# Cross-attention and FFN kernel: order of the last slots, place of two output weights, and last tiles in halves

## What was changed

Six edits, all of them about the last slots:

1. In slot 127 ScalarE takes the probabilities' cast, the exponentials and the cast of `pV` first and the exchange of query halves (the rope of the last head) after them.
2. The late two of the four output weights of the last group (h = 2, 3) are loaded and split in slot 125 in place of slot 128, into the buffers of the value weights.
3. In slot 129 VectorE takes the ffn statistics of tile 8 after the mask and the maximum of the softmax, its normalising after the low part of the probabilities, and `out_low` last.
4. The last `project_o` (pair 127) runs as two column halves of 256, each with its own add and `bn_stats`.
5. The products of the ffn run as four high, then four low, in place of alternating; for tile 14 the high ones precede the transposes of tile 15.
6. The last ffn tile is taken, added and stored in two halves.

```diff
+LAST = HALVES * GROUPS - 1
...
-        out += [((8 * G + 3, 8 * G + 4, 8 * G + 8, 8 * G + 8)[h] if G else 5 + h, "o", G, h) for h in range(4)]
+        late = 8 * G + 8 if G < LAST else 8 * G + 5
+        out += [((8 * G + 3, 8 * G + 4, late, late)[h] if G else 5 + h, "o", G, h) for h in range(4)]
...
+                if o_late(a, b):
+                    return *o_place(a, b), o_half(UR, b), wo[4 * g + b], d_u[b - 2], LAST // 2 + 2
...
+                    if kind == "o" and o_late(a, b):
+                        sp.wait_ge(e_vp, v_count(STEPS - 3, 3))
...
             def store(f):
                 sp.wait_ge(v_fa, f + 1)
+                if f == 15:
+                    sp.dma_start(out[f][:, 0:256], acc[:, 7, 0:256]).then_inc(d_out[7], 16)
+                    sp.wait_ge(v_fa, f + 2)
+                    sp.dma_start(out[f][:, 256:512], acc[:, 7, 256:512]).then_inc(d_out[7], 16)
+                    return
...
+            def ffn_high(f):
...
+                for c, dst in ffn_halves(f):
+                    for k in range(4):
+                        pe.matmul(dst, FH[f_place(f)][:, k], W4[:, k, c], start=k == 0, stop=False)
+            def ffn_low(f):
+                pe.wait_ge(v_fl, f + 1)
+                for c, dst in ffn_halves(f):
+                    for k in range(4):
+                        made = pe.matmul(dst, FL[f_place(f)][:, k], W4[:, k, c], start=False, stop=k == 3)
+                    made.then_inc(e_fm, 1)
...
+                if m == PAIRS - 1:
+                    pe.wait_ge(v_pn, PAIRS)
+                    for i in range(2):
+                        c, dst = last_half(pO, pS, i)
+                        for h, (oh, ol) in enumerate(O):
+                            pe.matmul(dst, AH[:, m % 2, h], oh[:, c], start=h == 0, stop=False)
+                            pe.matmul(dst, AH[:, m % 2, h], ol[:, c], start=False, stop=False)
+                            made = pe.matmul(dst, AL[:, m % 2, h], oh[:, c], start=False, stop=h == 3)
+                        made.then_inc(e_op, 1)
+                    return
...
+                if is_last(n - 1) and FFN_AT[n - 1] >= 14:
+                    ffn_high(FFN_AT[n - 1])
                 if n in FFN_AT:
                     turn_f(FFN_AT[n])
                 if is_last(n - 1):
-                    ffn(FFN_AT[n - 1])
+                    if FFN_AT[n - 1] < 14:
+                        ffn_high(FFN_AT[n - 1])
+                    ffn_low(FFN_AT[n - 1])
...
-                if n == PAIRS - 1:
-                    exchange(n)
                 if 0 <= m - 1 < PAIRS:
                     ...
                         act.copy(PS[ROWS[i], i, :], pT[ROWS[i], 0:256]).then_inc(a_ph, 1)
...
                         made = act.activation(v4[:, a], v4[:, a], ACT.Exp, bias=nmx[:, a:a + 1],
                                               accum_out=rsum[:, a:a + 1])
                     made.then_inc(a_ex, 1)
+                if n == PAIRS - 1:
+                    out_high(m - 2)
+                    exchange(n)
                 if 0 <= m - 1 < PAIRS:
                     ...
                         act.copy(PS[ROWS[1 - i], i, :], PS[ROWS[i], i, :].bitcast(F32)).then_inc(a_px, 1)
...
+            def last_sums():
+                for i in range(2):
+                    c, src = last_half(pO, pS, i)
+                    dve.wait_ge(e_op, PAIRS + i)
+                    dve.tensor_tensor(acc[:, 7, c], src, acc[:, 7, c], ALU.add).then_inc(v_ac, 1)
+                    dve.wait_ge(v_ac, PAIRS + i)
+                    made = dve.bn_stats(amax[:, 6 * i:6 * i + 6], acc[:, 7, c])
...
-                if n in FFN_AT:
+                if n in FFN_AT and FFN_AT[n] not in (8, 15):
                     statistics("f", FFN_AT[n])
...
                     dve.tensor_reduce(nmx, v.rearrange("p (a k) -> p a k", a=4), AX.X, ALU.max,
                                       negate=True).then_inc(v_mx, 1)
+                if n in FFN_AT and FFN_AT[n] == 8:
+                    statistics("f", 8)
...
+                if n in FFN_AT and FFN_AT[n] == 8:
+                    normalise("f", 8)
-                if 0 <= m - 2 < PAIRS and n > PAIRS:
+                if 0 <= m - 2 < PAIRS and n > PAIRS + 1:
                     out_low(m - 2)
```

More of the change, by code:

```diff
@@ L253, in lo_made, with o_late, o_half, o_place @@
             return (v_lo if lo_on_dve(i) else g_lo), lo_count(i)
+        def o_late(G, h):
+            return G == LAST and h >= 2
+        def o_half(a, h):
+            return a.rearrange("p k t -> p (k t)")[:, 512 * h - 1024:512 * h - 512]
+        def o_place(G, h):
+            if o_late(G, h):
+                return o_half(UH, h), o_half(UL, h)
+            r = (4 * G + h) % WO_RING
+            return OH[:, r], OL[:, r]
         def weight(kind, a, b):
@@ L266, in weight @@
                 i = 4 * a + b
+                if o_late(a, b):
+                    return *o_place(a, b), o_half(UR, b), wo[4 * g + b], d_u[b - 2], LAST // 2 + 2
                 r = i % WO_RING
-                return OH[:, r], OL[:, r], OR[:, r], wo[4 * g + b], d_o[r], i // WO_RING + 1
+                return *o_place(a, b), OR[:, r], wo[4 * g + b], d_o[r], i // WO_RING + 1
             j = 4 * (a % 2) + b
@@ L337, in mask_at, with last_half, ffn_halves @@
             return n - 3 if 0 <= n - 3 < 8 else n - (HALF - 2) + 8 if 0 <= n - (HALF - 2) < 8 else None
+        def last_half(first, second, i):
+            c = slice(256 * i, 256 * i + 256)
+            return c, (first, second)[i][:, c]
+        def ffn_halves(f):
+            p = proj[:, BANK["m", f], :]
+            return [last_half(p, pT, i) for i in range(2)] if f == 15 else [(slice(0, 512), p)]
         block = ctx.enter_context(nc.Block())
@@ L353, in load_stream @@
                         sp.wait_ge(e_vp, v_count(2 * (a - a % 2) - 3, 3))
-                    if kind == "o" and 4 * a + b >= WO_RING:
+                    if kind == "o" and o_late(a, b):
+                        sp.wait_ge(e_vp, v_count(STEPS - 3, 3))
+                    elif kind == "o" and 4 * a + b >= WO_RING:
                         before = 4 * a + b - WO_RING
@@ L420, in _ @@
             for j in range(8):
-                sp.wait_ge(d_out[j], 32)
+                sp.wait_ge(d_out[j], 32 if j < 7 else 48)
         @block.tensor
@@ L465, in turn_rope @@
                 made.then_inc(e_ct, 1)
+            def ffn_high(f):
+                b = bank(("m", f))
+                pe.wait_ge(a_fh, f + 1)
+                if f == 15:
+                    pe.wait_ge(v_pl, 2 * PAIRS)
+                for c, dst in ffn_halves(f):
[7 more added lines that the diff above has]
+                    made.then_inc(e_fm, 1)
             def ffn(f):
-                b = bank(("m", f))
-                pe.wait_ge(v_fl, f + 1)
                 if f == 0:
                     pe.wait_ge(a_w4, 8)
[L472 to L476, removed]
+                ffn_high(f)
+                ffn_low(f)
             def project_q(n):
@@ L553, in project_o @@
                 G = m // 8
-                rs = [(4 * G + h) % WO_RING for h in range(4)]
+                O = [o_place(G, h) for h in range(4)]
                 pe.wait_ge(v_al, m + 1)
@@ L557, in project_o @@
                     pe.wait_ge(v_ac, m)
-                if m % 8:
[L559 to L563, removed]
+                if m == PAIRS - 1:
[8 more added lines that the diff above has]
+                    return
+                if m % 8:
+                    for h, (oh, ol) in enumerate(O):
+                        pe.matmul(pO[:, :], AH[:, m % 2, h], oh, start=h == 0, stop=False)
+                        pe.matmul(pO[:, :], AH[:, m % 2, h], ol, start=False, stop=False)
+                        made = pe.matmul(pO[:, :], AL[:, m % 2, h], oh, start=False, stop=h == 3)
                         if m % 8 == 7 and h == 1:
@@ L567, in project_o @@
                     return
-                for h in range(4):
+                for h, (oh, _) in enumerate(O):
                     pe.wait_ge(a_hi, PLACE["o", G, h] + 1)
                     for a in (AH, AL):
-                        pe.matmul(pO[:, :], a[:, m % 2, h], OH[:, rs[h]], start=h == 0 and a is AH, stop=False)
-                for h in range(4):
+                        pe.matmul(pO[:, :], a[:, m % 2, h], oh, start=h == 0 and a is AH, stop=False)
+                for h, (_, ol) in enumerate(O):
                     pe.wait_ge(*lo_made(PLACE["o", G, h]))
-                    made = pe.matmul(pO[:, :], AH[:, m % 2, h], OL[:, rs[h]], start=False, stop=h == 3)
+                    made = pe.matmul(pO[:, :], AH[:, m % 2, h], ol, start=False, stop=h == 3)
                 made.then_inc(e_op, 1)
@@ L741, in _ @@
                         act.copy(PS[ROWS[1 - i], i, :], PS[ROWS[i], i, :].bitcast(F32)).then_inc(a_px, 1)
-                if 0 <= m - 2 < PAIRS and n <= PAIRS:
+                if 0 <= m - 2 < PAIRS and n <= PAIRS + 1 and n != PAIRS - 1:
                     out_high(m - 2)
@@ L765, in statistics @@
```

(27 more changed lines are left out.)

## What the kernel has to compute

```
x = x + attention(layernorm(x), ctx, ctx, pos, mask, Wq, Wk, Wv, Wo)
    q, k, v = (layernorm(x) @ Wq), (ctx @ Wk), (ctx @ Wv);  q, k rotated by position (rope)
    attn = softmax(where(mask == 0, -1e9, q @ k.T / sqrt(128)));  (attn @ v) @ Wo
x = x + (layernorm(x) @ quantize_mxfp4(W, block=32) + bias)
```

## The kernel as it stood

| what | value |
|---|---|
| time, median of 3 runs (range) | 1162.4 us (1160.86 to 1162.91) |
| profiled execution: time / span | 1160.84 us / 1158.9 us |
| PE busy | 1134.3 us (98%) |
| DVE, ACT, POOL busy | 818.8, 763.1, 636.7 us (71%, 66%, 55%) |
| PE in the chain that ended last | 88% |
| PE clock granted, every slice | 0.9 or more of full speed |
| PE busy from 1102.2 to 1115.0 us | 10.15 of 12.8 us |
| PE busy from 1121.5 to 1134.5 us | 13.00 of 13.0 us |
| PE busy from 1145.3 us to the end | 9.35 of 13.6 us |

### Its profile

How to read it: one execution, slowest core, us unless ns; L and a number is a source line. 1 busy time by engine, 2 the same in 40 slices (tenths; PEclk the granted TensorE clock), 3 DMA queues, 4 the chain that set the end, 5 groups by cost and what they waited for, 6 DMA issues and landing times.

```text
span 1158.9 us, 19640 instructions
## 1 busy us (share of the span) xinstructions
PE 1134.3 (98%) x6320; PEld 974.1 (84%) x6320; DVE 818.8 (71%) x1744; ACT 763.1 (66%) x2297; POOL 636.7 (55%) x524
## 2 busy tenths in 40 slices
PE   5999999999999999999999999999999999999998
PEld 3788888888888888888888788888888888888875
DVE  7777777777777877678887756666666666666687
ACT  4576766667776766778765557676766677666663
POOL 6864644455453664569665455554654445554432
PEclk9999999999999999999999999999999999999999
DMA  7210201112110111134112121010201112020001
GB/s 231 86 55 33 92 15 33 60 42 64 28 56 24 57 49 38 57 100 134 53 51 82 64 84 55 28 56 19 82 4 35 47 37 64 20 64 1 2 28 64
DMA packets 51604, 63.47 MB, mean 55 GB/s; under 512 B 8752, under 2 KB 27312, under 8 KB 51504
## 3 DMA queue, kind: packets, MB, share of 16 engines
q1 hardware_dynamic: 50592, 59.86, 16.6%
q0 software_dynamic: 768, 2.10, 0.6%
q10 hardware_dynamic: 144, 0.26, 0.1%
HBM read 58.01 MB, written 4.19 MB: 54 GB/s over the span
## 4 chain that ended last, share of the span: by engine, by line
PE 88%; POOL 4%; issue 4%; DVE 3%; ACT 1%; DMA 0%; POOLq 0%; DVEq 0%; ACTq 0%
PE proj L430 14%; PE proj L429 14%; PE proj L431 14%; PE pS L518 9%; PE pO L561 8%; PE pO L562 8%; PE pO L563 8%; PE pV L548 2%; PE pV L549 2%; PE pT L531 2%; PE pO L571 2%; PE pO L574 1%; POOL tiny L1013 1%; PE proj L443 1%; POOL acc L1035 1%
## 5 line engine op out<-in xcount | busy, mean ns | idle before, releaser
L726 ACT CAST PS<-pT 64x256 fp32r<-64x256 f32 x256 | 93.9, 367 | 297.7 <-PE pV L549 293.9
L1042 POOL TENSOR_TENSOR t<-t,SIN 128x512 f32<-128x512 f32 x128 | 165.2, 1291 | 191.0 <-ACT t L693 190.6
L429 PE MATMUL proj<-XH,QH 128*128 128x512 f32 x512 | 202.0, 395 | 1.5 <-DVE XL L783 1.5
L431 PE MATMUL proj<-XH,QL 128*128 128x512 f32 x512 | 200.4, 391 | 0.0
L430 PE MATMUL proj<-XL,QH 128*128 128x512 f32 x512 | 200.2, 391 | 0.0
L561 PE MATMUL pO<-OH,AH 128*128 128x512 f32 x448 | 177.9, 397 | 0.0
L562 PE MATMUL pO<-OL,AH 128*128 128x512 f32 x448 | 175.4, 391 | 0.0
L563 PE MATMUL pO<-OH,AL 128*128 128x512 f32 x448 | 174.6, 390 | 0.0
L1047 POOL TENSOR_TENSOR qT<-qT,t 128x512 f32<-128x512 f32 x128 | 165.4, 1292 | 10.0
L825 DVE TENSOR_TENSOR qT<-proj,COS 128x512 f32<-128x512 f32 x128 | 88.4, 690 | 96.0 <-PE proj L431 57.3
L735 ACT ACTIVATE pS<-pS,tiny 128x64 f32<-128x64 f32 x512 | 143.1, 279 | 12.1 <-DVE tiny L966 7.7
(11 more groups left out here) (142 smaller groups left out, 2548.7 us busy)
## 6 DMA issues: line engine op xcount, KB each, us to landing
QR<-wq SPq DMA_DIRECT2D x64, 256.0 KB, 2.6
OR<-wo SPq DMA_DIRECT2D x64, 256.0 KB, 3.0
CR<-ctxT SPq DMA_DIRECT2D x16, 256.0 KB, 4.4
KR<-wk SPq DMA_DIRECT2D x16, 256.0 KB
UR<-wv SPq DMA_DIRECT2D x16, 256.0 KB, 3.7
out<-acc SPq DMA_DIRECT2D x16, 256.0 KB, 2.0
acc<-x SPq DMA_DIRECT2D x15, 256.0 KB, 3.0
rawx<-x SPq DMA_DIRECT2D x8, 256.0 KB, 3.0
```

The source lines that it names most:

```text
L429: pe.matmul(dst, lh, rh, start=k == 0, stop=False)
L431: made = pe.matmul(dst, ll, rh, start=False, stop=k == last)
L1042: pool.tensor_tensor(t[:, :], t[:, :], SIN[:, 512 * (s % 2):512 * (s % 2) + 512], ALU.mult).then_inc(g_qs, 1)
```

## Timing with the edit

About level: a run takes 0.27% less time than it did.

| what | before | after |
|---|---|---|
| time, median of 15 runs each (range) | 1162.52 us (1160.86 to 1163.99) | 1159.01 us (1158.7 to 1160.71) |
| ratio after / before, 95% interval | | 0.9973 (0.9966 to 0.9981) |
| profiled execution: time / span | 1160.84 / 1158.9 us | 1159.31 / 1157.1 us |

The medians are 3.5 us apart and the ratio says 3.1 us (2.2 to 4.0). Executions of one kernel fall in steps about 1.4 us apart (1160.9, 1162.4 and 1163.9 us before the change), so a median moves with how many of them fall in each step; the fastest executions are 2.2 us apart (1160.86 and 1158.70 us). No trace was taken in a higher step. The device time is also longer than the span, by 1.9 us before and 2.2 us after, so a gain inside the span does not reach the time whole.

A forecast was written before the change was run, and what follows sets the result against it. TensorE was taken to bound the kernel up to slot 127, with waits for the softmax from slot 128. 2.3 us before the last output projection plus 1.5 us at the end gave 1162.4 - 3.8 = 1158.6 us, range 1156.4 to 1160.8.

The forecast's parts named there:

- the first exponentials would start 0.85 us sooner: Slot 127: exponentials taken before the exchange start about 0.85 us earlier, closing TensorE's 0.67 us wait; about 0.8 us kept into slot 129.
- the 1.77 us nearly vanish: Slot 129: TensorE's 1.77 us wait of the scores for `sm` nearly vanishes, as exponentials run beside statistics and normalising.
- the forecast for slots 127 to 129 together: Scores that started at 1115.05 come near 1112.6, 2.4 us earlier in all.
- VectorE, lagging more than before, should just keep up: After slot 129: VectorE, full nearly without a break, just keeps up; 2.3 us carried to the last output projection.
- moving the weights keeps their split out of slot 128: Slot 128: moved weights cost TensorE nothing and keep their split out of this slot's chain; no separate gain given.
- the end gives 1.5 us: End: halves hide about 0.6 us, high products fill a 1.06 us gap but delay last transposes about 0.3; together 1.5 us.
- the last store lands after the same time: End of the kernel: the last store should land after the same time as before.
- The strongest way to slower: End: half-width products bound by weight loads, near 3 us more, VectorE's backlog eating the gain; near 1165 us; slower 0.04.

## Review

### Why the prediction was right in direction and time, and wrong in some of its steps

The main cause of the measured outcome is VectorE's order in slot 129. With the reordering of slot 129 alone (it also moves one cast on ScalarE, worth about 0.1 us as an estimate) the kernel took 1159.72 us for 1162.3 us. The ffn statistics, the power on GpSimd and the normalising no longer stand ahead of the mask and the maximum; they run beside ScalarE's exponentials, and the distance between two scores falls from 7.18 to 5.70 us. The second cause is the end: with the halves, the high products ahead and the half stores alone it took 1160.71 us, with the fastest executions only 0.5 us below those of the kernel before. The two edits on slots 127 and 128 alone took 1162.36 us and gave nothing.

Point by point:

- That the first exponentials would start 0.85 us sooner and carry about 0.8 us into slot 129: wrong, and this step failed. They came 0.33 us sooner, measured from the last query projection (5.30 us after it for 5.63). The maximum was not all they waited for: on ScalarE they stand behind the cast of the probabilities, whose one buffer is free only when the values of the pair before have been taken; that cast waited for these products until 1099.83 us. Even the 0.33 us was lost in the next slot, as the exchange of 1.2 us then stood ahead of the copies that the next values need. The prediction named this delay but took it for small; with the exchange put behind the copies 0.62 us came back in the trace, and the kernel took 1158.33 us (6 runs). Net of slots 127 and 128: 0.03 us, not 0.8.
- That reordering slot 129 makes the 1.77 us nearly vanish: right. The distance fell by 1.48 us, where the forecast for slots 127 to 129 together was 2.4.
- That VectorE, lagging more than before, should just keep up: nearly right. The stretch up to the last output projection grew by 0.19 us, where 0.1 was allowed.
- That moving the weights keeps their split out of slot 128: right as a mechanism. Undoing it in the changed kernel cost 0.5 us, with waits of 0.19 and 0.74 us for the low parts. It repairs what the later exchange costs; the two edits together gave no gain.
- That the end gives 1.5 us: right in kind, 1.36 us up to the last add. The last transposes came 0.24 us sooner after the last output projection (6.09 us for 6.33), and 1.12 us were gained behind them (3.68 us for 4.80), where high products of the last tile overlap its low part and the second add is a half of 0.42 us. But this is not what reached the time: 0.4 us were lost behind the last add and 0.3 us outside the span, which the sum had at nothing, so the end was worth about 0.6 us.
- That the last store lands after the same time: wrong, by 0.3 to 0.4 us. The span ended 2.90 us after the last add for 2.47. A single whole store ended 2.77 us after it and the time was the same, 1158.98 us, so the division is neither cost nor gain. The Trainium skill, Perfetto Trace Analysis, section DMA Optimizations, says that splitting a transfer may let the whole complete sooner when the DMA engines are mostly idle; no gain of that kind was measured here. Why the last store takes longer after its add than before was not settled.
- The strongest way to slower, half-width products bound by their weight loads: it did not happen. The starts of the 256-column products stood 0.12 us apart, for 0.23 at 512 columns, each with a weight load of its own.

The time came out 3.5 us below before for 3.8 forecast. That the two are so close is in part luck. The traces account for 2.25 us, of which 0.3 us are lost outside the span, and the fastest executions are 2.2 us apart. The forecast had 0.8 us too much in slots 127 and 128 and some 0.9 us too much at the end. What made up for it, about 1.3 us, is a difference that no trace shows and that the forecast did not name: the two medians lie in different steps. Executions of one kernel lie in steps about 1.4 us apart. Of the kernel before, 3 of 15 executions lay in its fastest step, later 8 of 28 and 11 of 20 (the last two on different chips); of the changed kernel 12 of 15 did.

Chance or the chip may have a part in that share, as it moved with the kernel unchanged (its median was 1162.3 us on one chip and 1161.11 us on another). But the new order of slot 129 may have a part too. Of the 70 executions without it that have a granted clock on record, 33 show a mean TensorE clock of 0.997 of full speed, every one of them in a higher step; their lowest steps show 0.999 to 1.0. Of 53 executions with the new order none shows 0.997. In the session that measured most of these kernels, the new order alone put 8 of 11 executions in the fastest step, where the kernel before had 8 of 28. So the 1.77 us wait that it takes away may also have led to a lower clock and a higher step in some executions. This was not shown: no trace caught such an execution, some executions with the new order lie in a higher step at 0.998 to 1.0, and what makes the steps stays open.

### What to carry to other kernels

An operation that is moved up starts when the next wait in front of it ends, so look up what its predecessors on the same engine wait for, here a single buffer read by TensorE, before its whole lead is booked. Whatever is moved back to make room needs the same question: who reads what now stands behind it, here the copies that the next values need and the rotation on GpSimd. The order that paid was the one in which side work of one engine fills the time in which that engine would wait for another on the critical path.

The time of a kernel can move by more than its trace explains, here by 1.3 us; compare the fastest executions and the shares of the steps too, before a median is credited to a mechanism.

### What the runs showed of the hardware that was not expected

- Halving the width of TensorE's float32 products from 512 to 256 columns, with twice the weight loads, cost next to nothing: 24 products took 3.06 us from the first start to the next instruction (1144.43 to 1147.49), where 12 of full width took 2.94 us (1145.30 to 1148.24).
- A VectorE add of 256 columns took 0.42 us for 0.69 at 512, and the statistics 0.43 for 0.69, so two halves cost about 0.16 us more than one whole; here halving paid because the first half ran beside TensorE's products.
- The mean granted clock differs between executions of one kernel by 0.003 of full speed at most, and in the kernels with the old order of slot 129 it goes with the step: 0.999 to 1.0 in the fastest, and 0.997 or 0.998 in the higher ones but for two executions of the kernel before at 0.999.
